# Order of the layer norms of a pair of batches in the last stage of a decoder kernel

### Which function is being tuned?

```python
def _L1_xattn_ref(tgt, memory, ...):
    # scores masked to the diagonal: the softmax is the identity, sa = v
    sa = jnp.einsum('bnm,bmc->bnc', attn, v) @ sa_out_w.T + sa_out_b
    x = _ln(tgt + sa, ln1_g, ln1_b)
    ...                                   # 8 heads of 32 over memory
    ca = ca @ mha_out_w.T + mha_out_b
    x = _ln(x + ca, ln2_g, ln2_b)
    ff = jax.nn.relu(x @ lin1_w.T + lin1_b) @ lin2_w.T + lin2_b
    return _ln(x + ff, ln3_g, ln3_b)

x = _layernorm(x + _L1_attn_ref(x, ...), axis=-1)      # norm 3 of the kernel
x = _layernorm(x + _L1_xattn_ref(x, ctx_1024, ...), axis=-1)   # norms 4, 5, 6, 7
x = _layernorm(x + _L1_ffn_ref(x, ...), axis=-1)       # norm 8
```

### Which lines change?

VectorE's statistics of a tile are issued behind the sum of the next tile (`sums`), and the last one with the aggregates (`moments`). The first batch is normalised between the second batch's second and third tile, its turned copy is taken before the second batch is normalised, and TensorE projects the first batch ahead of turning the second. In norm 5 the second batch is turned behind the first batch's first linear. Norms 6 take the new statistics only.

```diff
@@ -1216,26 +1216,26 @@
                         tr_ev(TR_CB, e_CT[b.p][:, 0, :], b)
                     for b in pair:
                         keys(b)
-                for b in pair:
-                    ln_e(b, 3)
+                ln_e(pair[0], 3)
                 for b in pair:
                     tr_ev(TR_LND, e_XT[b.p][:, 0, :], b)
-                for b in pair:
+                    if b.p == 0:
+                        ln_e(pair[1], 3)
                     for c in range(KC):
                         pj(b, PJ_EV + c, s_vT[b.p][:, c, :], ACT.Identity, bias=cols[:, C_VB + c:C_VB + c + 1])
-                for b in pair:
-                    ln_e(b, 4)
+                ln_e(pair[0], 4)
                 for b in pair:
                     tr_ev(TR_E1, e_XT[b.p][:, 0, :], b)
-                for b in pair:
+                    if b.p == 0:
+                        ln_e(pair[1], 4)
                     for c in range(KC):
                         pj(b, PJ_EQ + c, s_qT[b.p][:, c, :], ACT.Identity, 32.0 ** -0.5, cols[:, C_QB + c:C_QB + c + 1])
                 attend(pair[0], AT_E, 32, lambda i, q: PS[:, 2 * (i % 2) + q, :], 4, e_probs, e_pT)
-                for b in pair:
-                    ln_e(b, 5)
-                for b in pair:
-                    tr_ev(TR_E2, e_XT[b.p][:, 0, :], b)
+                ln_e(pair[0], 5)
+                tr_ev(TR_E2, e_XT[0][:, 0, :], pair[0])
+                ln_e(pair[1], 5)
                 first_linear(pair[0])
+                tr_ev(TR_E2, e_XT[1][:, 0, :], pair[1])
                 for b in ahead:
                     tr_ev(TR_CB, e_CT[b.p][:, 0, :], b)
                 ln_e(pair[0], 6)
@@ -1717,10 +1715,10 @@
                 for b in pair:
                     for t in range(T):
                         tm(b, TM_MHA + t, s_oT[b.p], t, wmha)
-                for b in pair:
-                    tr(b, TR_E2, e_R[b.p], ln=5)
+                tr(pair[0], TR_E2, e_R[0], ln=5)
                 tr_free(pair[0], TR_E2)
                 first_linear(pair[0])
+                tr(pair[1], TR_E2, e_R[1], ln=5)
                 second_linear(pair[0])
                 if r == 0:
                     context((Two(1, 0), Two(1, 1)))
@@ -2144,12 +2142,38 @@
             def done(b, i):
                 v.wait_ge(ln_out, LN(b, i) * T + T)
 
-            def sum_up(b, u):
-
-                for t in range(T):
+            def sums(b, u, tiles):
+
+                for t in tiles:
                     src = tm_wait(b, u + t)
                     v.tensor_tensor(e_R[b.p][:, t, :], src[:, 0:D], e_R[b.p][:, t, :], ALU.add).then_inc(tm_ev, 1)
+                    if t:
+                        v.wait_ge(tm_ev, TM(b, u + t - 1) + 1)
+                        v.bn_stats(bst_e[b.p][:, t - 1, :], e_R[b.p][:, t - 1, :])
+
+            def moments(b, u):
+
                 v.wait_ge(tm_ev, TM(b, u + T - 1) + 1)
+                own.link(v.bn_stats(bst_e[b.p][:, T - 1, :], e_R[b.p][:, T - 1, :]))
+                for t in range(T):
+                    ins = v.bn_aggr(mv_e[b.p][:, t, :], bst_e[b.p][:, t, :])
+                ins.then_inc(ln_mv, 1)
+
+            def norm_of_pair(pair, u, i, rows, turned, with_last):
+
+                first, second = pair
+                sums(first, u, range(T))
+                moments(first, u)
+                sums(second, u, (0, 1))
+                ln_b(first, i, e_R[0], *rows)
+                sums(second, u, (2, 3))
+                moments(second, u)
+                done(first, i)
+                tr_ev(first, turned, e_XT[0][:, 1, :])
+                ln_b(second, i, e_R[1], *rows)
+                done(second, i)
+                if with_last:
+                    tr_ev(second, turned, e_XT[1][:, 1, :])
 
             def with_bias(b, row, src=None):
                 own.link(v.tensor_tensor(e_R[b.p], e_R[b.p] if src is None else src, bias_e(row), ALU.add))
@@ -2218,41 +2242,30 @@
                     v.wait_ge(ld_x2[b.p], (r + 1) * 16)
                     own.link(v.tensor_tensor(e_X[b.p], c_x(b), R_all[:, b.b], ALU.add))
                     ln_a(b, 3, e_X[b.p])
-                for b in pair:
-                    ln_b(b, 3, e_X[b.p])
+                    if b.p == 0:
+                        ln_b(b, 3, e_X[0])
                 if r == 0:
                     for b in pair:
                         values_e(b)
-                for b in pair:
-                    done(b, 3)
-                    tr_ev(b, TR_LND, e_XT[b.p][:, 1, :])
+                done(pair[0], 3)
+                tr_ev(pair[0], TR_LND, e_XT[0][:, 1, :])
+                ln_b(pair[1], 3, e_X[1])
+                done(pair[1], 3)
+                tr_ev(pair[1], TR_LND, e_XT[1][:, 1, :])
                 for b in pair:
                     with_bias(b, R_SAB, e_X[b.p])
-                for b in pair:
-                    sum_up(b, TM_SA)
-                    ln_a(b, 4, e_R[b.p])
-                for b in pair:
-                    ln_b(b, 4, e_R[b.p], R_L1G, R_L1B)
-                for b in pair:
-                    done(b, 4)
-                    tr_ev(b, TR_E1, e_XT[b.p][:, 1, :])
+                norm_of_pair(pair, TM_SA, 4, (R_L1G, R_L1B), TR_E1, True)
                 for b in pair:
                     with_bias(b, R_MHAB)
                 attend(pair[0], AT_E, 32, own, 4, OT_E, False, s_oT, False, e_pT)
-                for b in pair:
-                    sum_up(b, TM_MHA)
-                    ln_a(b, 5, e_R[b.p])
-                for b in pair:
-                    ln_b(b, 5, e_R[b.p], R_L2G, R_L2B)
-                for b in pair:
-                    done(b, 5)
-                    tr_ev(b, TR_E2, e_XT[b.p][:, 1, :])
-                for b in pair:
-                    with_bias(b, R_LIN2B)
-
                 first, second = pair
-                sum_up(first, TM_L2)
-                ln_a(first, 6, e_R[0])
+                norm_of_pair(pair, TM_MHA, 5, (R_L2G, R_L2B), TR_E2, False)
+                with_bias(first, R_LIN2B)
+                tr_ev(second, TR_E2, e_XT[1][:, 1, :])
+                with_bias(second, R_LIN2B)
+
+                sums(first, TM_L2, range(T))
+                moments(first, TM_L2)
                 for b in ahead:
                     context(b)
                 ln_b(first, 6, e_R[0], R_L3G, R_L3B)
@@ -2265,8 +2278,8 @@
                 done(first, 7)
                 quantised(first)
                 quantised_T(first)
-                sum_up(second, TM_L2)
-                ln_a(second, 6, e_R[1])
+                sums(second, TM_L2, range(T))
+                moments(second, TM_L2)
                 hidden(pair, 0)
                 ln_b(second, 6, e_R[1], R_L3G, R_L3B)
                 done(second, 6)
```

### What did one profiled run look like?

How to read it: one execution, slowest core, us unless ns; L and a number is a source line. 1 busy time by engine, 2 the same in 40 slices (tenths; PEclk the granted TensorE clock), 3 DMA queues, 4 the chain that set the end, 5 groups by cost and what they waited for, 6 DMA issues and landing times. The chain is left out here.

```text
span 4327.8 us, 51477 instructions
## 1 busy us (share of the span) xinstructions
PE 3685.8 (85%) x16568; PEld 1760.2 (41%) x16576; DVE 3043.2 (70%) x4067; ACT 2335.4 (54%) x4238; POOL 2359.3 (55%) x1238
## 2 busy tenths in 40 slices
PE   7979889889779995789888899889888986787785
PEld 3444444445369993222222222222222221445353
DVE  3566557556631112499999999999999998465656
ACT  4465456544622222677777767677667763252443
POOL 2354345434520003488988898888998886140230
PEclk9999999999979997788999989999899886898898
DMA  6000000000078883233434344443433344000000
GB/s 233 20 6 11 20 16 1 20 15 11 1 293 315 315 315 122 72 106 108 121 107 110 103 116 120 112 117 105 119 110 113 106 114 141 10 11 10 10 1 10
DMA packets 188421, 407.51 MB, mean 94 GB/s; under 512 B 30257, under 2 KB 76209, under 8 KB 182417
## 3 DMA queue, kind: packets, MB, share of 16 engines
q1 hardware_dynamic: 183232, 391.05, 28.7%
q0 software_dynamic: 4944, 13.51, 0.9%
HBM read 304.43 MB, written 32.90 MB: 78 GB/s over the span
## 5 line engine op out<-in xcount | busy, mean ns | idle before, releaser
L834 POOL TENSOR_TENSOR AR<-AR 128x1024 f32<-128x1024 f32 x512 | 1214.0, 2384 | 269.2 <-DVE AR L2089 257.3
L2089 DVE TENSOR_TENSOR_SCAN AR<-AR,PS 128x1024 f32<-128x1024 f32 x512 | 1169.9, 2285 | 18.8 <-POOL AR L834 3.2
L721 POOL TENSOR_TENSOR AR<-AR,rden 128x1024 f32<-128x1024 f32 x320 | 605.4, 1893 | 912.8 <-DVE rden L1816 846.0
L1140 ACT ACTIVATE AR<-AR,mcol 128x511 f32<-128x511 f32 x1024 | 671.5, 711 | 115.5 <-DVE AR L2089 113.3
L2081 DVE TENSOR_TENSOR PS<-AR,PS 128x1024 f32<-128x1024 f32 x512 | 628.6, 1228 | 57.9 <-PE PS L1578 42.0
L1593 PE MATMUL PS<-AR,upper 128*64 128x512 f32 x2048 | 638.9, 707 | 12.8 <-POOL AR L834 12.7
L1320 PE MATMUL PS<-ident,AR 128*128 128x128 f32 x2560 | 351.5, 281 | 104.6 <-POOL AR L721 89.5
L1320 PEld LDWEIGHTS PS<-ident,AR 128*128 128x128 f32 x2560 | 276.5, 142 | 330.9 <-POOL AR L721 214.5
L1578 PE MATMUL PS<-AR,sel 64*64 64x512 bf16 x1024 | 227.2, 440 | 177.6 <-DVE PS L2081 177.6
L908 ACT ACTIVATE AR<-PS 128x512 f32<-128x512 f32 x320 | 189.7, 593 | 261.1 <-PE PS L1320 260.0
L1506 PE MATMUL PS<-AR 128*128 128x512 f32 x512 | 287.0, 688 | 29.8 <-issue 10.4
(11 more groups left out here) (266 smaller groups left out, 5002.7 us busy)
## 6 DMA issues: line engine op xcount, KB each, us to landing
AR<-mid_cs SPq DMA_DIRECT2D x1024, 128.0 KB, 3.0
AR<-in_xw SPq DMA_DIRECT2D x39, 3072.0 KB, 10.4
AR<-AR SPq DMA_DIRECT2D x512, 128.0 KB, 2.9
mid_xs<-AR SPq DMA_DIRECT2D x32, 512.0 KB, 7.8
AR<-mid_xs SPq DMA_DIRECT2D x39, 128.0 KB, 9.6
mid_ys<-AR POOLq DMA_DIRECT2D x39, 128.0 KB, 8.0
AR<-in_ctx SPq DMA_DIRECT2D x8, 512.0 KB, 7.2
AR<-in_mask SPq DMA_DIRECT2D x4, 1024.0 KB, 5.4
```

The lines of the kernel that those rows point to most:

```text
L721: pool.tensor_tensor(probs[:, i % 4], probs[:, i % 4], rden[:, i % 4, :].rearrange("p (q o) -> p q o", o=1).to_broadcast([P, 2, 512]), ALU ...
L834: pool.tensor_tensor(m_HC[:, W % 3], m_H[:, W % 3, :].rearrange("p (c s) -> p c s", c=2), m_cb[:, W % 4:W % 4 + 1, :].to_broadcast([P, 2, ...
L1140: ins = act.activation(m_dA[:, W % 4, half, 1:512], m_dlr[:, G % 2, half, 1:512], ACT.Exp, scale=mcol[:, i // B, at:at + 1])
L2089: v.tensor_tensor_scan(m_H[:, W % 3, :], m_dA[:, W % 4].rearrange("p c s -> p (c s)"), PS[:, 4:6, :].rearrange("p c s -> p (c s)"), 0.0, A ...
```

### How long did it take before?

| | |
|---|---|
| time, median of 3 (lowest, highest) | 4316.02 us (4310.89, 4326.9) |
| the profiled execution: its own time | 4329.49 us |
| the profiled execution: span in the trace | 4327.8 us |
| TensorE busy (PE) | 3685.8 us, 85% |
| VectorE busy (DVE) | 3043.2 us, 70% |
| ScalarE busy (ACT) | 2335.4 us, 54% |
| GpSimd busy (POOL) | 2359.3 us, 55% |
| mean granted clock of TensorE | 0.916 of full speed |

### What did the forecast say?

In the last stage neither VectorE nor TensorE was taken to be full; their hand-overs set the end. Gains summed as 10 + 12 - 3 + 4 = 23 us, giving 4,292 us, range 4,281 to 4,305.

### Faster or slower?

The kernel now needs 0.51% less time.

| | before | changed |
|---|---|---|
| time, median (lowest to highest) | 4316.02 us (4310.89 to 4326.9) | 4292.86 us (4288.65 to 4297.6) |
| the profiled execution: its own time | 4329.49 us | 4288.65 us |
| span in the trace | 4327.8 us | 4287.0 us |
| start of the last stage (end of the last scan) | 3683.59 us | 3667.78 us |
| last stage | 644.2 us | 619.2 us |

The ratio of the times is 0.9949, 95% interval 0.9937 to 0.996: 23.2 us less by the medians. The two traces differ by 40.8 us, of which 15.8 lie ahead of the last stage, in code that the change leaves alone: the profiled execution of the kernel before was 13 us above its own median.

The account below looks back on a forecast made before the run.

Parts of the forecast that it names:

- The first batch's projections start 7.3 us earlier: Norm of the attention sums: projections of the first batch start about 8.8 us behind the last sum, where it was 16.2.
- Norm 4: 5 gained a round, 10 in two: Norm of the attention sums: 7.3 us earlier start, about 2 taken back by the second batch's turn and exposed copy.
- Norm 5: 6 gained a round, 12 in two: Norm before the feed-forward: first linear starts 7 us earlier, the second batch's turn behind it takes back 1.
- Norm 3, at the head of each round, loses 2.5 and 0.5: First norm: second batch's add and statistics move ahead of value sums, its turn splits projections; 2.5 us lost, then 0.5.
- Behind the second linears three hidden statistics save 1.05 each time, 4 in all: Four sums behind the second linear lie on the chain; three hidden statistics save 1.05 us at each, 4 in all.
- At norms 4 and 5 statistics of all but the last tile hide behind the tile waits: VectorE's statistics of every tile except the last cost nothing on the chain, leaving 0.8 us for last statistic and aggregate.
- last statistic and aggregate 0.8: First of the summed times from the first batch's last sum to its projections at norm 4: 0.8 us on VectorE.
- five terms for the start: Norm 4, last sum to projections: statistic and aggregate 0.8, two tiles 1.2, reciprocal and passes 3.6, remainder 2.4, copy 0.7.
- The strongest way to no gain: Exposed turn, copy and ScalarE's square root in series per batch cost 4 us more at each of six norms; time 4,317.

### Why was the prediction right in its sum, and where its terms missed?

**The main cause.** Norm 4 stands behind the self-attention's output and norm 5 ahead of the feed-forward; each comes once in each of two rounds. Nearly all of the 23.2 us come from these four places, where VectorE used to sum and normalise both batches of a pair before TensorE projected the first. The change moves the second batch's work out from between the first batch's last sum and its projection. From the start of the tiles ahead of norm 4 to its first projection the kernel took 20.1 us before and 12.2 after, in both rounds alike, and at norm 5 20.3 and 12.5.

Three steps make up the 21.5 us that the traces show at these four places, each read from a kernel that has the steps before it (and with whatever clock TensorE was granted there):

- Statistics issued between the tile sums, and no order changed: 4.9 us. That kernel took 4308.53 us beside 4315.44 for the one before.
- VectorE's new order on top (the first batch normalised and copied early), with TensorE still turning both batches before it projects the first: 7.2 more. That kernel took 4303.37, with norm 3 as in the change.
- TensorE projecting the first batch ahead of turning the second: 9.5 more.

TensorE's step depends on VectorE's: with TensorE's order alone, and VectorE's as before, the kernel took 4319.26 beside 4315.37, nothing gained, as the first batch's copy still stood behind both normalisations. With the whole order but the statistics in a block it took 4298.82, 16.6 gained; this and the 6.9 of the statistics alone add up to the gain of the change.

Step by step:

- *The first batch's projections start 7.3 us earlier.* Measured 7.9 at norms 4 and 5 of both rounds. Right, by a sum in which one term was too small and others too large (below).
- *Norm 4: 5 gained a round, 10 in two.* Measured 5.9 and 3.7, 9.5 in all. The mechanism was right; the two rounds differ by TensorE's clock. The first batch's eight projections took 5.37 us in the first round and 6.15 in the second (granted clock 0.67 and 0.59), where the 16 of both batches had taken 8.82 and 7.44 before (0.78 and 0.94).
- *Norm 5: 6 gained a round, 12 in two.* Measured 6.4 and 5.6. Right.
- *Norm 3, at the head of each round, loses 2.5 and 0.5.* Measured 2.9 and 0.9. In the first round the mechanism held: the second batch's add and statistics come ahead of the values' sums, and the turn splits the projections; 0.3 of it is clock. In the second round no value sums stand there. The first projection starts 3.0 us earlier, the split takes back 1.8, and the loss comes from the 16 projections, which took 9.7 us in two groups (the first of them at a granted clock of 0.60) where they had taken 7.6 in one (0.91). With norm 3 alone put back in its old order the kernel took 4290.83 us; the interval of that ratio overlaps the changed kernel's, so the loss is shown by the trace and not by the time.
- *Behind the second linears three hidden statistics save 1.05 each time, 4 in all.* This term was over-sized: 0.87 and 0.78 were measured, 3.3 in all. Only two statistics are hidden. The third tile's is issued behind the fourth tile's sum, so two of the four still follow the last sum, 0.33 and 0.34 us on the chain where four took 1.42. That is 0.75; the 0.1 more in two of the four places is the 64 matmuls ahead, 14.00 us for 14.10.
- *At norms 4 and 5 statistics of all but the last tile hide behind the tile waits.* This step failed. Of the first batch's statistics those of two tiles fell into the 0.44 us gaps between its sums, and the third tile's did not, for the reason just given. The second batch's last tiles were waiting already when VectorE came to them, so nothing was hidden there. In the prediction's sum for the start the term "last statistic and aggregate 0.8" was therefore too small: 1.1 us lie between the last sum and the second batch's. Other terms were too large by more (two tiles of the second batch took 1.0, not 1.2; remaining tiles and moments 2.0, not 2.4), so the start came 8.3 us behind the last sum, 8.8 forecast. Forecasts that I built on the same step were about twice too large: 11 us expected for putting the statistics in a block, 5 to 6 measured; 12 for having them alone, 7 measured.
- *The strongest way to no gain*, an exposed turn, copy and square root at each batch that eats 4 us more at each norm, did not happen. The second batch's turn and copy cost 1.9 us between the projections. ScalarE's square root came back while VectorE summed the second batch's first two tiles: it was done at 3730.24 us of the trace, and VectorE came to the reciprocal, which needs it, at 3730.81 without an idle gap.

The terms sum to 21.0 us by the trace (9.5 + 12.0 - 3.8 + 3.3) against 23 forecast. A further 3.7 of the 25.0 between the traces (0.3 stay unassigned) are matmuls whose order the change doesn't touch and that ran at another granted clock: 8.58 us before (0.80) against 6.88 (1.00) for the first context projections, 7.94 (0.87) against 6.87 (1.00) for the second ones, 10.06 (0.70) against 7.13 (1.00) for 16 matmuls of the second batch's first linear in round two, and 0.5 and 1.5 the other way in the last feed-forwards of the two rounds. The first 1.7 of it is luck of one execution: those projections come ahead of every changed line, and they took 8.58 us in the traces of all five variants too. For the others it stays open whether they follow from the change. So part of the near-exact agreement of 4,292 with 4292.86 is luck between terms. The prediction's own roundings are small: its five terms for the start add up to 8.7, not 8.8, and 4316.02 less 23 is 4,293.

Granted clock at norm 4, from the view of stretches (stretch, its length; busy time of TensorE, its weight loads, VectorE, ScalarE and GpSimd; clock as a share of 2.4 GHz; DMA share and GB/s). First the kernel before, both batches' projections; then the changed kernel, first batch's and second batch's:

```profile
3759.40:3768.30 8.90, 8.89 (x17) 3.46 (x15) 3.05 (x3) 2.66 (x4) 0.00 (x0) 0.78 0.00 0
```

```profile
3737.10:3742.30 5.20, 5.17 (x8) 2.17 (x9) 3.35 (x9) 0.69 (x1) 0.00 (x0) 0.67 0.00 0
3744.30:3747.90 3.60, 3.60 (x8) 1.38 (x8) 2.22 (x2) 0.69 (x1) 0.00 (x0) 1.00 0.00 0
```

The stretch ahead of the first group, 3724.90 to 3737.10, still had a clock of 1.00, with waits of 1.1 and 2.2 us between TensorE's groups; then the clock was at its lower level of 1.2 GHz for part of the first group (0.67 is a mean of both levels) and back at 2.4 GHz for the second. The second batch's group took 3.67 us in every round of every kernel with a split. The Trainium skill, "TensorE: Matmul & The Clock Gate", Part 1, says that "the default state is throttled, and activity releases the throttle"; the trace agrees with the release, 0.67 in the first group and 1.00 in the second.

### What carries over to other kernels?

Where two engines hand a pair of work items back and forth, follow one item from its last input to the next engine and count what of the other item stands in between. The engine that hands over has to change first: the early projection alone brought nothing (4319.26 beside 4315.37 us), the early hand-over without it a part (7.2 us at norms 4 and 5, on top of the statistics), and the early projection on top of it the larger part (9.5). Small work put between waits is free only where the waits are: ask for each item whether the engine is idle there, and which pieces still stand behind the last input (two of four statistics here). And an order that pays at two norms can cost at a third, where the moved work lands ahead of something another engine waits for (norm 3, 2.9 us lost in the first round).

### What did the runs show that I had not expected?

- When a group of matmuls behind a stretch with waits is split, the slow part stays in the first half, and its time varies by the round: at norm 4 eight equal matmuls took 5.15 to 6.52 us as the first group, and 3.67 in every round as the second.
- A delay can vanish with the clock. With the statistics in a block the projections of norm 5 start 0.9 us later than in the changed kernel in both rounds, yet the second linear starts 29.81 and 29.82 us behind the tiles against 29.74 and 29.89: the group of 32 matmuls in between took 15.67 us in both rounds (0.89 granted in the first), in place of 16.48 (0.85) and 16.64. Over norms 4 and 5 of both rounds the block cost 1.0 us in the trace, and not four times 0.9.
- The attention between the norms took 90.82 us, within 0.02, in all the traces, though it started at different points.
- Up to 1.6 us may be left at each of the four places (an estimate from the idle time): with the first batch turned and ScalarE's copy done at 3735.53 us of the trace, TensorE waits until 3737.13 for VectorE's copy, which stands behind the second batch's last sums and moments. No kernel was run with that copy moved ahead of them.
